# A GNN layer and a routed FFN on one core: one-tile groups in the second half of the edges, and another order of the first work

**Trace summary.** The page is one execution under the profiler, slowest core; times in us unless marked ns, Lnnn a source line. Parts: engine busy times, 40 slices in busy tenths (PEclk is TensorE's granted clock), DMA queues, the critical chain, the costliest instruction groups (busy, mean ns, idle before and its releaser), DMA issues.

```text
span 224.3 us, 3338 instructions
## 1 busy us (share of the span) xinstructions
PE 202.6 (90%) x1147; PEld 159.9 (71%) x1147; DVE 154.4 (69%) x340; ACT 96.3 (43%) x233; POOL 36.9 (16%) x67
## 2 busy tenths in 40 slices
PE   3305969999999999899999999999999999999993
PEld 1205857777777767788888888778886788876882
DVE  7979896999999993342424997769925986353322
ACT  3559697999998721232321001143222630132100
POOL 6647000000000000799000000292000000000000
PEclk9999979999999999999999999999999999999999
DMA  5930060000000600004000000000000002200022
GB/s 180 391 80 0 4 188 0 0 3 0 1 3 1 180 10 1 4 22 165 0 3 0 0 1 0 0 3 0 0 0 0 3 0 94 94 3 0 1 94 94
DMA packets 5969, 9.11 MB, mean 41 GB/s; under 512 B 1344, under 2 KB 1728, under 8 KB 5952
## 3 DMA queue, kind: packets, MB, share of 16 engines
q1 hardware_dynamic: 5808, 8.83, 11.6%
q10 hardware_dynamic: 144, 0.07, 0.1%
HBM read 6.80 MB, written 2.10 MB: 40 GB/s over the span
## 4 chain that ended last, share of the span: by engine, by line
PE 83%; DVE 9%; ACT 5%; issue 1%; DVEq 0%
PE bank L591 20%; PE bank L717 20%; PE bank L682 13%; PE bank L647 10%; PE bank L803 9%; ACT statn L460 3%; PE bank L710 3%; PE bank L747 2%; PE bank L788 1%; DVE statn L934 1%; DVE wgl L947 1%; DVE stats L961 1%; PE bank L617 1%; DVE onehot L924 1%; DVE moving L982 1%
## 5 line engine op out<-in xcount | busy, mean ns | idle before, releaser
L682 PE MATMUL bank<-moving,statn 128*128 128x288 bf16 (+5 forms) x384 | 46.0, 267 | 11.2 <-DVE moving L982 11.1
L682 PEld LDWEIGHTS bank<-moving,statn 128*128 128x128 bf16 x384 | 31.3, 107 | 25.8 <-DVE moving L982 13.8
L460 ACT ACTIVATE statn<-onehot,w_res 128x128 bf16<-128x128 bf16 x128 | 39.1, 395 | 0.1
L717 PE MATMUL bank<-hwh,aTh 128*128 128x512 f32 x64 | 26.0, 407 | 1.0 <-DVE aTl L898 1.0
L898 DVE TENSOR_TENSOR aTl<-bank,aTh 128x512 fp32r<-128x512 f32 x16 | 10.4, 686 | 22.3 <-ACT aTh L393 22.3
L717 PE MATMUL bank<-hwl,aTh 128*128 128x512 f32 x64 | 25.1, 392 | 0.0
L717 PE MATMUL bank<-hwh,aTl 128*128 128x512 f32 x64 | 24.9, 390 | 0.0
L975 DVE TENSOR_TENSOR adj<-adj,bank 128x288 f32 (+5 forms) x53 | 19.4, 366 | 5.1 <-PE bank L682 4.2
L934 DVE TENSOR_TENSOR statn<-onehot,w 128x1024 bf16<-128x1024 bf16 x32 | 22.3, 707 | 0.0
L393 ACT CAST aTh<-bank 128x512 fp32r<-128x512 f32 x16 | 8.8, 586 | 24.0 <-PE bank L710 24.0
L982 DVE TENSOR_TENSOR moving<-iota_win,col 128x1152 bf16<-128x1152 bf16 (+4 forms) x25 | 16.8, 673 | 1.5 <-DVE offs L1026 1.0
(11 more groups left out here) (158 smaller groups left out, 393.8 us busy)
## 6 DMA issues: line engine op xcount, KB each, us to landing
x_sb<-in_x_dram SPq DMA_DIRECT2D x8, 256.0 KB, 6.4
out_dram<-y_sb SPq DMA_DIRECT2D x8, 256.0 KB, 2.0
stage<-in_L_gnn_W_dram SPq DMA_DIRECT2D x1, 1024.0 KB, 5.9
stage<-in_L_ffn_W_dram SPq DMA_DIRECT2D x1, 1024.0 KB, 5.0
biasb<-in_L_gnn_bias_dram SPq DMA_DIRECT2D x1, 256.0 KB, 5.3
dst_i<-in_dst_dram ACTq DMA_DIRECT2D x1, 64.0 KB, 2.2
src_i<-in_src_dram SPq DMA_DIRECT2D x1, 64.0 KB, 2.0
ew<-in_edge_weight_dram SPq DMA_DIRECT2D x1, 64.0 KB, 2.7
```

Source lines behind the costliest of these rows:

```text
L460: ins = act.activation(statn[:, b % 3, 2, i, :], onehot[:, b, i, :], ACT.Copy, scale=w_res[:, 1, b * BT + i:b * BT + i + 1])
L682: ins = pe.matmul(bank[2 + g % HB][:, 0:win * SH], statn[:, q % 3, part, t % BT, :], moving[:, t % MR, 0:win * SH], start=part == 0 and t ...
L717: ins = pe.matmul(abank(("gnn", t))[:, :], a[:, cb, s * P:(s + 1) * P], bb[:, cb, :], start=first and m == 0, stop=last and m == 2)
```

**Old kernel.**

| what | before |
|---|---|
| time, median of 3 (lowest, highest) | 224.45 us (224.38, 226.03) |
| the profiled execution: its own time, its span | 226.02 us, 224.3 us |
| TensorE (PE) busy | 202.6 us, 90% |
| VectorE (DVE) busy | 154.4 us, 69% |
| ScalarE (ACT) busy | 96.3 us, 43% |
| GpSimd (POOL) busy | 36.9 us, 16% |
| the window 67 to 78 us: PE, DVE, ACT busy | 11.00, 10.31, 8.60 of 11.00 us |
| adds into `adj` (L975) | 53 |

**Task.**

```python
x = x + gnn(layernorm(x), W, bias, src, dst, edge_weight)      # x is 1024 x 512
x = x + ffn(layernorm(x)[None], Wr, br, Wgate, bgate, W1, W3, W2)[0]

def gnn(H, W, bias, edge_row, edge_col, edge_val):             # 16384 edges, rows = src, columns = dst
    HW = H @ W
    msgs = edge_val[:, None] * HW[edge_col]
    return relu(segment_sum(msgs, edge_row, 1024) + bias)

def ffn(x, ...):                                               # 16 experts in 4 groups, hidden size 32
    tw = routing_weights(xf, Wr, br, Wgate, bgate)
    for e in range(16):
        h = silu(xf @ W1[e]) * (xf @ W3[e])
        out = out + tw[:, e:e + 1] * (h @ W2[e])
```

**Patch.**

`SHAPE` changes for batches 8 to 15: two batches of (1 tile, 14 nodes), one of (1, 16), five of (1, 20), where there were 2 tiles and 24, 32 or 36 nodes. There are 85 groups instead of 53, and the widest range is 24 nodes. The register loads of a batch's columns are 8 instead of 4 there. The work before and around the first batches is put in another order: `move(1)` to `move(3)`, the one-hots and parts of batch 2 and the statistics of the first two x tiles come before the loop; the group bases are kept already scaled (`base8`), and `offs` is made by ScalarE; ScalarE zeroes a quarter of `adj`; GpSimd's constants and weight roundings change places.

```diff
-SHAPE = [(8, 8), (8, 16), (8, 24), (4, 20)] + [(2, 16)] * 2 + [(2, 20)] * 2 + [(2, 24)] * 2 + [(2, 32)] * 2 + [(2, 36)] * 4
+SHAPE = [(8, 8), (8, 16), (8, 24), (4, 20)] + [(2, 16)] * 2 + [(2, 20)] * 2 + [(1, 14)] * 2 + [(1, 16)] + [(1, 20)] * 5
...
+            for i in range(2):      # ScalarE
+                a = ADJ_V + i * (ADJ_A - ADJ_V) // 2
+                act.activation(adj[:, a:a + P * P // 16].rearrange("p (b c) -> p b c", c=P),
+                               ones[:, :].unsqueeze(1).broadcast_to([P, P // 16, P]), ACT.Copy, scale=0.0)\
+                   .then_inc(S["c_adj"], 1)
...
-            act.copy(tmin[:, :], tbank("base")[:, 0:P]).then_inc(S["edge_copied"], 1)
+            act.activation(tmin8[:, :], tbank("base")[:, 0:P], ACT.Copy, scale=float(SH)).then_inc(S["edge_copied"], 1)
...
             for q in range(NB):      # ScalarE
-                if q == 0:
-                    roots(0)
                 if q + 1 < NB:
                     third_parts(q + 1)
+                if q == 0:
+                    act.wait_ge(S["based"], len(BY_SIZE))
+                    act.copy(offs[:, :], base8[0:1, :]).then_inc(S["offs_done"], 1)
+                    roots(0)
...
-                v.tensor_reduce(gmin[:, g0:g1], tmin[:, t0:t1].rearrange("p (g i) -> p g i", i=size), AX_X,
+                v.tensor_reduce(base8[:, g0:g1], tmin8[:, t0:t1].rearrange("p (g i) -> p g i", i=size), AX_X,
                                 ALU.min).then_inc(S["based"], 1)
                 v.wait_ge(S["based"], i + 1)
-                link(v.tensor_scalar(base8[:, g0:g1], gmin[:, g0:g1], float(SH), float(WC // 2), ALU.mult, ALU.add))
...
+            group_bases(0)      # VectorE
             parts(0, 0)
-            group_bases(0)
             move(0)
             parts(0, 1)
             onehots(1)
             parts(1, 0)
+            move(1)
             parts(1, 1)
-            group_bases(1)
+            for i in range(1, len(BY_SIZE)):
+                group_bases(i)
+            x_stats((0, 1)).then_inc(S["std_req"], 1)
+            onehots(2)
+            parts(2, 0)
+            for c in (2, 3):
+                move(c)
+            parts(2, 1)
             for q in range(NB):
...
                     for c, (first, _) in enumerate(CHUNKS):
-                        if q and GROUP_OF[first] == g:
+                        if q > 2 and GROUP_OF[first] == g:
                             move(c)
                     if g >= LAG:
                         add(g - LAG)
-                    if i == 0 and q + 2 < NB:
+                    if i == 0 and 1 <= q and q + 2 < NB:
                         onehots(q + 2)
-                    if i == (2 if n == 4 else n - 1) and 1 <= q and q + 1 < NB:
+                    if i == n // 2 and 2 <= q and q + 1 < NB:
                         parts(q + 1, 0)
-                    if i == n - 1 and 1 <= q and q + 1 < NB:
+                    if i == n - 1 and 2 <= q and q + 1 < NB:
                         parts(q + 1, 1)
                         windows(q + 1)
                 if q == 0:
-                    x_stats((0, 1)).then_inc(S["std_req"], 1)
-                    group_bases(2)
-                    v.tensor_scalar(offs[:, :], gmin[0:1, :], float(SH), None, ALU.mult).then_inc(S["offs_done"], 1)
                     v.wait_ge(S["offs_done"], 1)
                     windows(0)
-                    windows(1)
-                if q == 1:
                     roots(0)
                     x_stats((2, 3)).then_inc(S["std_req"], 1)
-                if q == 2:
-                    roots(1)
+                    windows(1)
+                    windows(2)
+                if q == 1:
                     for k in range(K):
                         gnn_weight_rest(k)
+                    roots(1)
+                if q == 2:
                     x_stats((4, 5))
```

More of the change, by code:

```diff
@@ L44 @@
 ADJ_V = NC // 4
+ADJ_A = NC // 2
+AM = 8
 E2 = 32 + E
@@ L139, in gnn_ffn @@
         gmm = sb("gmm", [P, 2], F32)
-        gmin = sb("gmin", [P, NG], F32)
         base8 = sb("base8", [P, NG], F32)
-        tmin = sb("tmin", [P, ET], F32)
+        tmin8 = sb("tmin8", [P, ET], F32)
         combs = sb("combs", [P, ET], F32)
@@ L306, in _ @@
                    allow_small_or_imprecise_dtypes=True).then_inc(S["c_iota"], 1)
+            g.memset(tie[:, :, :], 1.0).then_inc(S["c_tie0"], 1)
+            g.memset(tw[:, :, :], 0.0).then_inc(S["c_tie"], 1)
+            g.wait_ge(S["prep"], 4)
+            for i in range(AM):
+                a, b = ADJ_A + i * (NC + WC - ADJ_A) // AM, ADJ_A + (i + 1) * (NC + WC - ADJ_A) // AM
+                g.memset(adj[:, a:b], 0.0).then_inc(S["c_adj"], 1)
             for g0, g1 in BY_WINDOW:
-                g.memset(wrow[:, GROUPS[g0][0]:GROUPS[g1 - 1][0] + GROUPS[g1 - 1][1]], float(GROUPS[g0][2])).then_inc(S["c_kwin"], 1)
-            g.iota(kwin[:, :], pattern=[[WMAX, NKW + 1]], base=-WMAX, channel_multiplier=0,
+                g.memset(wrow[:, GROUPS[g0][0]:GROUPS[g1 - 1][0] + GROUPS[g1 - 1][1]], float(SH * GROUPS[g0][2])).then_inc(S["c_kwin"], 1)
+            g.iota(kwin[:, :], pattern=[[WC, NKW + 1]], base=-WC, channel_multiplier=0,
                    allow_small_or_imprecise_dtypes=True).then_inc(S["c_kwin"], 1)
[L311 to L314, removed]
             def spans():
                 g.wait_ge(S["edge_copied"], 4)
-                g.wait_ge(S["based"], 3)
+                g.wait_ge(S["based"], len(BY_SIZE))
                 for g0, g1 in BY_SIZE:
@@ L324, in spans @@
                                     tmax_row[:, t0:t1].rearrange("p (g i) -> p g i", i=size),
-                                    gmin[0:1, g0:g1].unsqueeze(2).broadcast_to([1, g1 - g0, size]),
+                                    base8[0:1, g0:g1].unsqueeze(2).broadcast_to([1, g1 - g0, size]),
                                     ALU.subtract).then_inc(S["spanned"], 1)
-                g.wait_ge(S["spanned"], 3)
+                g.wait_ge(S["spanned"], len(BY_SIZE))
                 g.wait_ge(S["c_kwin"], len(BY_WINDOW) + 1)
@@ L329, in spans @@
                 g.tensor_tensor(span[:, :], span[:, :], wrow[:, :], ALU.subtract).then_inc(S["spanned"], 1)
[L331 to L352, removed]
@@ new lines, in routing_constants @@
+            def routing_constants():
+                g.memset(expf[:, :, :], 1.0).then_inc(S["c_exp0"], 1)
+                g.affine_select(out=tie[:, :, :], in_=tie[:, :, :], compare_op=ALU.is_gt, fill=0.0, base=0,
+                                pattern=[[1, G], [-1, G]], channel_multiplier=0).then_inc(S["c_tie"], 1)
+                g.wait_ge(S["c_exp0"], 1)
+                g.affine_select(out=expf[:, :, :], in_=expf[:, :, :], compare_op=ALU.is_ge, fill=0.0, base=0,
+                                pattern=[[P, 4], [1, P]], channel_multiplier=-32).then_inc(S["c_exp1"], 1)
+                g.wait_ge(S["c_exp1"], 1)
+                g.affine_select(out=expf[:, :, :], in_=expf[:, :, :], compare_op=ALU.is_ge, fill=0.0, base=31,
+                                pattern=[[-P, 4], [-1, P]], channel_multiplier=32).then_inc(S["c_exp"], 1)
+                g.wait_ge(S["c_exp"], 1)
+                g.tensor_copy(expand[:, :, :], expf[:, :, :]).then_inc(S["c_expand"], 1)
@@ L354, in _ @@
             spans()
[L355 to L359, removed]
+            g.wait_ge(S["c_tie0"], 1)
+            g.wait_ge(S["nbody_done"], 2)
+            routing_constants()
             n = 0
[L361 to L368, removed]
@@ L369, in _ @@
-            for which, st, hi_t, lo_t in (("d_w1", 1, w1h, w1l), ("d_w3", 0, w3h, w3l), ("d_w2", 1, w2h, w2l)):
+            for which, st, hi_t, lo_t in (("d_w1", 1, w1h, w1l), ("d_w3", 0, w3h, w3l), ("d_w2", 1, w2h, w2l)):
+                if which == "d_w2":
+                    g.wait_ge(S["d_small"], 16 * 5)
+                    wrg = wrg_raw[:, :, :, :].rearrange("p s k e -> p k s e")
+                    for k in range(K):
+                        hi = wrg2[:, k, 0, :].rearrange("p (s e) -> p s e", s=5)
+                        lo = wrg2[:, k, 1, :].rearrange("p (s e) -> p s e", s=5)
+                        g.tensor_copy(hi, wrg[:, k]).then_inc(S["split_hi"], 1)
+                        n += 1
+                        g.wait_ge(S["split_hi"], n)
+                        g.tensor_tensor(lo, wrg[:, k], hi.bitcast(F32), ALU.subtract).then_inc(S["split_hi"], 1)
+                        n += 1
@@ L370, in _ @@
                 g.wait_ge(S[which], 16)
                 if which == "d_w1":
-                    g.wait_ge(S["nbody_done"], 2)
                     g.wait_ge(S["tr_hi"], HI.index(("a", 0, 0)) + 1)
@@ L407, in _ @@
             act.wait_ge(S["e_ready"], 2)
-            act.copy(combs[:, :], bank[6][:, 0:P]).then_inc(S["edge_copied"], 1)
+            act.activation(combs[:, :], bank[6][:, 0:P], ACT.Copy, bias=float(-WC // 2)).then_inc(S["edge_copied"], 1)
             act.wait_ge(S["tr_ready"], 2)
```

(38 more changed lines are left out.)

**Predicted.** It took VectorE to bound batches 8 to 15: some 45 us against 35.5, so 10 us lost, with about 3 us back from the first work. Net 7 us slower, 231.5 us, range 226.5 to 237 us.

**Effect.** Change in run time: +7.5%.

| what | before | after |
|---|---|---|
| time, median (lowest, highest) | 224.43 us (224.38, 226.03), 4 runs | 242.14 us (241.03, 242.97), 4 runs |
| ratio to the kernel before, 95% interval | | 1.0751 (1.0701 to 1.0802) |
| the profiled execution: its own time, its span | 226.02, 224.3 us | 242.57, 240.8 us |
| first move of batch 8 to the start of the last add (timeline of VectorE) | 50.22 to 86.91 us: 36.7 us | 47.42 to 103.84 us: 56.4 us |

The account below looks back on a forecast made before the run.

Parts of the forecast that it names:

- VectorE as the engine that sets the pace: Batches 8 to 15: after the change VectorE, not TensorE, is the longer, at some 45 us against 35.5 us before.
- the load of the columns: Batches 8 to 15: eight column loads instead of four may expose another 0.3 us each, an estimate.
- Adds one behind the other: VectorE, batches 8 to 15: an add behind another takes 0.51 us, five of eight adds; a batch costs 5.8 us.
- the sum of some 45 us: VectorE's total for batches 8 to 15, against 35.5 us before, so 10 us are lost.
- TensorE would need 6 to 8 us less: Batches 8 to 15: ranges of 112 to 160 columns instead of 192 to 288 save 6 to 8 us of matmul time.
- TensorE's saving would vanish in waits for VectorE: Batches 8 to 15: the 6 to 8 us less matmul time brings nothing, as TensorE waits for VectorE.
- The last batch was put at 4.5 us: Batch 15 on VectorE: less to build, so about 4.5 us, with batch 14 at about 5.5 us.
- The first work would give back 3 us: Work before and around the first batches: `offs` on ScalarE, scaling folded into a copy, earlier moves and one-hots; about 3 us back.

**Why the prediction was wrong.**

The main cause of the measured outcome, 17.7 us slower by the medians: a tile that is a group of its own needs its own column in a register of VectorE, and filling and using those registers holds the queue that feeds VectorE. With the column loads of the second half left out, the changed kernel took 232.56 us in place of 242.14 (ratio to the kernel before 1.0288 in place of 1.0751): 9.6 us by the medians, 10.4 by the ratios. With the address instruction of each add gone as well it took 227.53 us (ratio 1.0082), another 4.6 to 5.0 us. Both figures hold what TensorE's clock gave back: its mean from 56 to 67 us was 0.72, then 0.87, then 1.00.

The prediction was 231.5 us, 226.5 to 237, slower. The direction was right, and so was VectorE as the engine that sets the pace; the load of the columns was the term sized far too small. Step by step:

- VectorE, not TensorE, would set the pace of batches 8 to 15. Right: with fixed columns in place of the true ones and no wait for the last add, TensorE's work unchanged, the kernel took 221.88 us, and the granted clock was 1.00 from 45 to 78 us.
- Adds one behind the other would come every 0.51 us, a batch so costing 5.8 us without the loads. Right, with the address instruction of each add inside that figure (without it they come every 0.42 us): 0.52 us at 160 columns, and batch 14, which builds no one-hot, took 6.64 us, of which 1.02 us is the load's gap. That leaves 5.6 us, where the sum without the one-hot gives 5.2; a sixth add is chained when the one-hot is not there to stand behind it, which is 0.3 us of the rest.
- Eight column loads in place of four "may expose another 0.3 us each (an estimate)"; for each batch, as the sum of some 45 us takes it, that is 2.1 us. This is the step that failed, and no row stood behind the figure. A block of eight takes 1.84 us and leaves 1.02 to 1.09 us of VectorE idle in six batches, and 2.07 us where the loop count is loaded too (0.7 us of that is its own): 8.4 us in place of 2.1. Another 0.7 us of idle, up to whose end a block of eight runs too, lies ahead of batch 8, outside the stretch that was summed. The length could be had from the trace before: a block of four took 0.96 us and one register 0.31 us, so 0.22 us for each further register and 1.84 us for eight; less the 1.1 us of work that was queued there, 0.7 us a batch. The rest is that the chained adds leave only 0.75 us queued. With pairs of tiles as before and only the blocks made eight registers long, the same gap came up, 0.58 to 0.68 us in six batches, and the kernel was 4.8 us slower by the ratio.
- TensorE would need 6 to 8 us less. Right in the work, and half lost to the clock: the 384 matmuls for `adj` held it 46.0 us before, 41.7 us in the changed kernel, and 38.0 us with loads and address instructions gone, where the clock stayed at 1.00.
- TensorE's saving would vanish in waits for VectorE. Right, but the sum stopped there. After TensorE had idled, its granted clock fell (0.72 on average from 56 to 67 us and from 78 to 90 us), and then VectorE waited for TensorE too. The waits over the 0.20 us that any chained add has come to some 2.6 us, 1.02 and 1.04 us the largest. This is read from the trace; no run held the clock up by itself. The busy time of a stretch alone doesn't tell when it falls: with only the column loads left out, 9.26 of 11.00 us busy came ahead of a mean of 0.87, and with fixed columns 8.63 of 11.00 us came ahead of 1.00. With the loads and address instructions gone the clock stayed at 1.00 there.
- The last batch was put at 4.5 us. It took 6.1 us up to the start of the last add: ten adds in a row, the last two groups' among them, and 0.7 us of waits for TensorE.
- The first work would give back 3 us. Over-sized: with that part of the change alone the kernel took 224.07 us against 225.94 (ratio 0.9952, 1.1 us; lowest against lowest 2.0 us). Which part of it fell short was not tried.

The second half was summed to 45.4 us and measured 56.4. Of the 11.0 us, 6.3 come from the load blocks (with the loop count's own 0.7), 1.9 from waits for TensorE ahead of the last batch, 1.6 from the last batch, and 1.2 are spread over the other batches. The Trainium skill, in "Runtime: NRT & Kernel Launch", section "Instruction fetch mechanics", gives about 200 ns for each register of a TENSOR_LOAD, even in bulk, for loads from HBM. The trace agrees in size, with 0.22 us for each further register, though `offs` lies on the chip here.

That splitting the block of eight in two would win 7 us was expected by the same thought, "four are free", and failed: 240.00 us, 2 to 3 us won. How much a block costs is its length less the work that is already queued when it begins, at each place anew.

**What to carry to other kernels.**

Count what every finer group costs in the engine's queue, not only in its busy time: a column loaded to a register (0.22 us), an address worked out behind a wait (0.1 us) and a wait on one's own last result (0.2 us) show as idle time with "issue" or with another engine's name beside it, and busy times stay equal. Look up the queue's instructions (DVEq) in the view of the line before estimating them, and compare a block's length with what is queued ahead of it. Here the finer grouping pays only without such loads and waits, and little even then: the ratio was 0.9832 without them, where the other order of the first work alone gave 0.9952, and 1.0751 with them.

**What the runs showed that was not expected.**

- Registers that repeat are cheaper than new ones: with four columns used over and over in batches 8 to 15, 64 of 85 address instructions were gone and chained adds came every 0.42 us in place of 0.52, as with constant columns.
- A separate load whose result nothing uses wasn't in the program that ran; four unused registers in one block with four used ones were (blocks of up to 1848 ns). The number of TENSOR_LOAD lines in the trace (16, as before) is what shows it; the time of 225.93 us alone would have been read as "loads are free".
